# Cross attention's normalised values move from their PSUM bank to an SBUF tile

**Profile.** One profiled execution on the slowest core, in us unless ns is written; L12 is line 12 of the kernel. 1 busy time (PEld: TensorE's weight loads), 2 busy tenths in 40 slices (PEclk: granted clock), 3 DMA queues, 4 the chain that ended last, 5 costly groups with the idle time before them and its releaser, 6 DMA issues. The chain is left out here.

```text
span 3582.4 us, 57656 instructions
## 1 busy us (share of the span) xinstructions
PE 3150.9 (88%) x17440; PEld 2309.3 (64%) x17440; DVE 2383.5 (67%) x4323; ACT 1937.2 (54%) x4463; POOL 1309.5 (37%) x1170
## 2 busy tenths in 40 slices
PE   6999999879489999999999999999937999990699
PEld 4777777657366666666666666666625888770487
DVE  7888888657456666666666666666766665776753
ACT  4677777645345555544455554445433335777763
POOL 3333333324245555555555555555521110000000
PEclk9999999989789999999999999999978999995899
DMA  1111111033321111111111111111034455879674
GB/s 63 39 35 31 31 31 34 29 114 123 101 49 47 46 32 48 42 35 48 40 45 45 32 48 38 39 47 41 16 149 162 141 174 190 277 275 365 241 258 153
DMA packets 286100, 336.09 MB, mean 94 GB/s; under 512 B 137616, under 2 KB 162192, under 8 KB 284304
## 3 DMA queue, kind: packets, MB, share of 16 engines
q1 hardware_dynamic: 281072, 313.58, 28.1%
q0 software_dynamic: 4896, 20.97, 1.5%
HBM read 221.22 MB, written 113.25 MB: 93 GB/s over the span
## 5 line engine op out<-in xcount | busy, mean ns | idle before, releaser
L1483 DVE TENSOR_REDUCE b_neg_max<-b_max 112x1 fp32r<-112x750 f32 x512 | 480.8, 939 | 404.1 <-PE b_max L1286 400.4
L1568 POOL TENSOR_TENSOR b_summed<-b_summed,b_expo 125x448 f32<-125x448 f32 x512 | 615.4, 1202 | 341.2 <-ACT b_expo L1395 317.1
L1395 ACT ACTIVATE b_expo<-b_score 125x448 f32<-125x448 f32 x768 | 406.4, 543 | 507.3 <-PE b_score L1306 495.8
L1320 PE MATMUL b_pv<-b_expo,b_v 125*64 125x224 f32 x3072 | 346.9, 361 | 0.0
L1286 PE MATMUL b_max<-b_k_split,b_q_twice 128*112 128x512 f32 (+1 forms) x1024 | 299.3, 374 | 41.1 <-DVE b_neg_max L1483 39.7
L1306 PE MATMUL b_score<-b_q_twice,b_k_split 128*125 128x448 f32 x768 | 296.8, 386 | 28.6 <-ACT b_expo L1395 28.5
L711 POOL TENSOR_TENSOR a_prob<-a_prob,a_inv_total 112x448 f32<-112x448 f32 (+1 forms) x128 | 164.8, 1309 | 346.4 <-DVE a_inv_total L637 346.4
L1306 PE MATMUL b_score<-b_q_max,b_k_max 128*125 128x448 f32 x768 | 281.0, 366 | 0.0
L1320 PEld LDWEIGHTS b_pv<-b_expo,b_v 125*64 125x64 f32 x3072 | 197.8, 136 | 114.3 <-issue 61.2
L1286 PEld LDWEIGHTS b_max<-b_k_split,b_q_twice 128*112 128x112 f32 x1024 | 146.4, 176 | 181.5 <-DVE b_neg_max L1483 111.7
L75 PE MATMUL d_prod<-f_wd_high,f_d_ot_high 128*128 128x512 f32 x336 | 132.7, 395 | 123.1 <-DVE f_d_ot_low L2442 123.1
(11 more groups left out here) (314 smaller groups left out, 8529.4 us busy)
## 6 DMA issues: line engine op xcount, KB each, us to landing
b_q<-qn SPq DMA_DIRECT2D x512, 56.0 KB, 2.0
b_craw<-in_ctx_t_dram SPq DMA_DIRECT2D x96, 250.0 KB, 2.7
gate<-f_g_out SPq DMA_DIRECT2D x84, 256.0 KB, 2.0
f_g_in<-gate SPq DMA_DIRECT2D x42, 512.0 KB, 4.2
up<-f_g_out SPq DMA_DIRECT2D x72, 256.0 KB, 2.4
f_o_u<-up SPq DMA_DIRECT2D x36, 512.0 KB, 8.5
f_d_p<-gated SPq DMA_DIRECT2D x72, 256.0 KB, 4.5
f_d_u<-up SPq DMA_DIRECT2D x72, 256.0 KB, 4.8
```

Source lines behind the costliest of these rows:

```text
L1320: m = pe.matmul(pv_bank[u % 2][h * XD:(h + 1) * XD, 0:SEQ], v[:, t, j, :], expo[place(u, t)][:, h * SEQ:(h + 1) * SEQ], start=t == 0, stop ...
L1395: act.activation(expo[place(u, t)][:, :], score_bank[t % 2][0:CW, 0:2 * SEQ], ACT.Exp).then_inc(exp_done, 1)
L1483: dve.tensor_reduce(neg_max[:, s:s + 1], max_bank[0:TQ, 0:CTX], AX.X, ALU.max, negate=True).then_inc(max_done, 1)
L1568: pool.tensor_tensor(summed[u % 2][:, :], first_[:, :], second[:, :], ALU.add).then_inc(summed_done, 1)
```

**Starting point.**

| | us |
|---|---|
| median of 3 runs (3584.09 to 3585.94) | 3585.12 |
| the profiled execution's own time | 3584.09 |
| its span | 3582.4 |
| TensorE matmuls busy | 3150.9 (88%) |
| VectorE busy | 2383.5 (67%) |
| ScalarE busy | 1937.2 (54%) |
| GpSimd busy | 1309.5 (37%) |

**Computes.**

```python
q = rmsnorm(q, q_norm_w)
k = rmsnorm(k, k_norm_w)
scores = jnp.einsum('bkgqd,bksd->bkgqs', q, k)
attn = jax.nn.softmax(scores.astype(jnp.float32), axis=-1).astype(q.dtype)
out = jnp.einsum('bkgqs,bksd->bkgqd', attn, v)
out = out.reshape(B, H, S_q, D).transpose(0, 2, 1, 3).reshape(B, S_q, H * D)
return out @ wo.T
```

**Change tried.** The quotient is written to a new SBUF tile `attn` instead of over the values in PSUM. The intermediate product of totals and reciprocals goes to the SBUF tile `excess` instead of over the totals in PSUM. The high and low halves read `attn`. TensorE may reuse a bank once the quotient is formed (`attn_done`), no longer once the low half is (`attn_low`). There is one `attn` tile, so the quotient waits for the low half of the unit before.

```diff
--- before.py
+++ after.py
@@ -1032,6 +1032,7 @@
         summed = [sb(f"summed{i}", [CW, 2 * SEQ]) for i in range(2)]
         recip = sb("recip", [P, SEQ])
         excess = sb("excess", [P, SEQ])
+        attn = sb("attn", [P, SEQ])
         attnt = pair("attnt", [P, NWO, SEQ])
         xres = sb("xres", [TQ, NQ, D])
         xout = sb("xout", [TQ, NQ, D])
@@ -1315,7 +1316,7 @@
                 if t == 0 and u % 4 == 0:
                     pe.wait_ge(v_done, at(b, 2, j // 2 + 1))
                 if t == 0:
-                    wait(pe, attn_low, at(b, U, u - 1))
+                    wait(pe, attn_done, at(b, U, u - 1))
                 for h in range(2):
                     m = pe.matmul(pv_bank[u % 2][h * XD:(h + 1) * XD, 0:SEQ], v[:, t, j, :],
                                   expo[place(u, t)][:, h * SEQ:(h + 1) * SEQ], start=t == 0, stop=t == CT - 1)
@@ -1404,7 +1405,7 @@
                 act.wait_ge(attn_done, at(b, U, u + 1))
                 if u % 4 == 0:
                     wait(act, wo_done, at(b - 1, 4, 2 * (u // 4) + 2))
-                act.activation(attnt[0][:, u, :], pv_bank[u % 2][:, 0:SEQ], ACT.Copy).then_inc(attn_high, 1)
+                act.activation(attnt[0][:, u, :], attn[:, :], ACT.Copy).then_inc(attn_high, 1)
 
             def split_values(b, half):
                 act.wait_ge(kv_raw, at(b, CT, CT))
@@ -1491,14 +1492,15 @@
 
             def quotients(b, u, _):
                 dve.wait_ge(recip_done, at(b, U, u + 1))
-                values, sums = pv_bank[u % 2][:, 0:SEQ], pv_bank[u % 2][:, SEQ:2 * SEQ]
-                own.done(dve.tensor_tensor(sums, sums, recip[:, :], ALU.mult))
-                own.done(dve.scalar_tensor_tensor(excess[:, :], sums, -2.0, recip[:, :], ALU.add, ALU.mult))
-                dve.scalar_tensor_tensor(values, excess[:, :], -1.0, values, ALU.mult, ALU.mult).then_inc(attn_done, 1)
+                own.done(dve.tensor_tensor(excess[:, :], pv_bank[u % 2][:, SEQ:2 * SEQ], recip[:, :], ALU.mult))
+                own.done(dve.scalar_tensor_tensor(excess[:, :], excess[:, :], -2.0, recip[:, :], ALU.add, ALU.mult))
+                wait(dve, attn_low, at(b, U, u))
+                dve.scalar_tensor_tensor(attn[:, :], excess[:, :], -1.0, pv_bank[u % 2][:, 0:SEQ], ALU.mult,
+                                         ALU.mult).then_inc(attn_done, 1)
 
             def low_attn(b, u, _):
                 dve.wait_ge(attn_high, at(b, U, u + 1))
-                dve.tensor_tensor(attnt[1][:, u, :], pv_bank[u % 2][:, 0:SEQ], bits(attnt[0][:, u, :]), ALU.subtract).then_inc(attn_low, 1)
+                dve.tensor_tensor(attnt[1][:, u, :], attn[:, :], bits(attnt[0][:, u, :]), ALU.subtract).then_inc(attn_low, 1)
 
             def residual(b, n):
                 half, q, i = output_step(n)
```

**Estimate beforehand.** TensorE was taken to set the pace in cross attention, busy 340.65 of 360 us. Of 11.5 us lost on VectorE and ScalarE little reaches it: 3585.1 + about 1.5 = 3586.6 us, 8 in 10 between 3577 and 3596 us.

**After the run.** Run time went up by 1.4%.

The changed kernel takes 3635.14 us (median) against 3585.24 us of the kernel before, measured beside it: a ratio of 1.0135, interval 1.0122 to 1.0147. It is 49.9 us slower; the forecast was 3586.6 us with a range up to 3596. One of the four timed runs of the changed kernel took 4748.68 us at a granted clock of 0.63; the ratio and its interval leave it out, and the median of the other three is 3634.47 us.

A forecast was written before the change was run, and what follows sets the result against it.

The forecast's parts named there:

- the price of two SBUF operands: VectorE's excess pass and low half in cross attention: at most about +25 ns each, 50 ns x 128 = 6.4 us.
- VectorE and GpSimd reading SBUF at once: Cross attention: may lengthen the mean of GpSimd's sums too; most is hidden, since they wait for exponentials anyway; no size given.
- the share that reaches the end: Of 11.5 us lost on VectorE and ScalarE, an eighth to a quarter reaches TensorE: 1.5 to 3 us.
- TensorE's total wait: TensorE's only wait on VectorE worth naming, for the maxima: 60.9 us in 960 us over 121 instructions.
- the earlier release of the bank: Values bank in cross attention, released by the product, not the low half: removes a wait that costs nothing now.
- ScalarE's pass from SBUF: ScalarE reads the 224-column quotient from SBUF: 392 ns against 352 ns from PSUM, +40 ns x 128 = 5.1 us.
- The strongest way to the other side: Leaving PSUM shortens the chain; a tenth of the maxima wait (about 9 us) returns: 3576 us; faster by over 0.2% 0.12.

**Why the prediction was wrong.**

**The main cause.** The change took the last PSUM operand out of VectorE's excess pass, the second of the three passes that form the quotient. With both operands in SBUF the pass waits for the end of the GpSimd pass that runs, for two of three held passes a sum of exponentials of about 1150 ns, for the third a low half of the context of about 1280 ns: its mean went from 392 to 860 ns with the minimum unchanged at 391. It stands in VectorE's list ahead of the row maxima of the next unit, which TensorE waits for. Moving that one product to SBUF and nothing else took 3631.8 us against 3586.9, 45 of the 49.9 us; moving it back to PSUM in the changed kernel took 3586.3 us, no loss at all; and with all GpSimd passes of the stage cut to 8 columns the changed kernel's pass took 392 ns again, and the kernel 3573.2 us.

**The step that failed** is the price of two SBUF operands, put at about +25 ns a pass, or 6.4 us for both passes. It measured +468 ns on the excess pass and +250 ns on the low half, 92 us of VectorE. The forecast did name VectorE and GpSimd reading SBUF at once, but only as a possible lengthening of GpSimd's sums, and priced nothing for VectorE. The 25 ns came from the key-scaling pass of 512 columns, 712 ns against 687 ns for one with an operand in PSUM. That mean was the wrong reading, for it shows one side of the collision only, and watered down: the median key scaling takes 685 ns, no longer than with an operand in PSUM, and nine of the 54 that took 856 to 872 ns lift the mean. In the kernel before, the key scaling and GpSimd's sums, one by one (minimum/median/maximum ns):

```profile
L1460 DVE TENSOR_TENSOR b_kn<-b_kv,b_k_root x54: 680/685/872, 1172.3 to 2003.6; 125x512 f32<-125x512 f32 x54
...
L1568 POOL TENSOR_TENSOR b_summed<-b_summed,b_expo x298: 1134/1149/3117, 1122.7 to 2077.7; 125x448 f32<-125x448 f32 x149
```

and its timeline around the key scaling (start us, us):

```profile
1172.34 1.29 DVE L1460 TENSOR_TENSOR b_kn<-b_kv,b_k_root 125x512 f32<-125x512 f32 x2
...
1173.58 4.33 POOL L1568 TENSOR_TENSOR b_summed<-b_summed,b_expo 125x448 f32<-125x448 f32 x2 [1.75 <-ACT b_expo L1395]
1174.40 1.28 DVE L1460 TENSOR_TENSOR b_kn<-b_kv,b_k_root 125x512 f32<-125x512 f32 x2
...
1178.23 2.36 POOL L1568 TENSOR_TENSOR b_summed<-b_summed,b_expo 125x448 f32<-125x448 f32 x2 [0.32 <-ACT b_expo L1395]
...
1179.54 0.39 DVE L1496 SCALAR_TENSOR_TENSOR b_excess<-b_pv,b_recip 128x224 f32<-128x224 f32 x1
...
1180.27 1.48 DVE L1460 TENSOR_TENSOR b_kn<-b_kv,b_k_root 125x512 f32<-125x512 f32 x2
```

Two sums take 2.36 us undisturbed and 4.33 us here: the key scaling, whose operands both lie in SBUF, was still running as the first sum began, and GpSimd waited. It let the second pair, begun 0.8 us later, go first as well, and the held sum ends 1.0 us after that pair; the same happens nine times in this stretch, with sums of 3094 to 3117 ns. Why the second pair went first isn't shown. Where GpSimd was first, at 1180.27, the pair of key-scaling passes took 1.48 instead of 1.28 us, as only 0.3 us of the sum was left. The excess pass at 1179.54 runs beside a sum at its 0.39 us, since one operand is in PSUM. All of this stood in the trace of the kernel before: the longest time, not the mean, gave it away.

The Trainium skill, page "SBUF — State Buffer", section "Who interferes with whom", says that a VectorE instruction with two SBUF inputs contends with a GpSimd instruction that reads SBUF. The Trainium skill says on the same page, "SBUF — State Buffer", section "SBUF: two separate sides", that whichever of the two starts first holds the ports they share for the whole instruction, while the other fully blocks. The trace agrees on the full block, from both sides: held excess passes end 0.24 to 0.26 us after a GpSimd pass, and a held sum took 3117 ns instead of 1149. On who goes first it agrees only in part, by the starts in the profile. In the kernel after, the low half below began 0.11 us after the second of these two sums, which began at 1136.05, and wasn't held; the two sums took 2.86 us, the second of them 1.49:

```profile
1134.68 2.86 POOL L1570 TENSOR_TENSOR b_summed<-b_summed,b_expo 125x448 f32<-125x448 f32 x2
...
1136.16 0.38 DVE L1503 TENSOR_TENSOR b_attnt_low<-b_attn,b_attnt_high 128x224 fp32r<-128x224 f32 x1
```

**The second miss** is the share that reaches the end. The forecast charged an eighth to a quarter of whatever VectorE and ScalarE lose, and named the low half as the pass on the path. The low half is hidden whole: with the product back in PSUM it took 768 ns instead of 392, and the kernel was no slower. The excess pass, which the forecast did not single out, pays: with it issued twice in the kernel before, an even 430 ns more per unit, the kernel took 28.5 us longer, half of what VectorE lost; of the uneven waits that the product in SBUF alone makes, 60 us, three quarters were paid. Even the 92 us at the forecast's own shares would have given 12 to 23 us and not 49.9. TensorE's total wait (60.9 us in 960) was a poor measure of slack, since it says how long TensorE waits now and not how much later a pass may end before TensorE waits longer.

**What held.** That TensorE's value matmuls never found it idle, so the earlier release of the bank could give nothing: with the release and without the product in SBUF the kernel took 3586.3 us. ScalarE's pass from SBUF was forecast at +40 ns and measured +31 (352 to 383), with no effect on the end. The strongest way to the other side, a shorter chain outside PSUM, did not appear: the passes that now write SBUF instead of PSUM gain 8 or 9 ns each (377 to 368, 395 to 387).

**What to carry to other kernels.**

Where GpSimd works beside VectorE, count the SBUF tensor operands of each VectorE pass before moving one out of PSUM: one in PSUM may be what lets the two engines overlap. Look for the collision in the minimum and maximum of both engines' passes, since the mean of one shows it only when that one comes second. Then price the delay at its place in the engine's list: ahead of a result that TensorE waits for it is paid, ahead of VectorE's own idle time it is free.

**What the runs showed of the hardware.**

- A VectorE pass of 224 columns with both tensors in SBUF, held by a GpSimd pass, ended 0.24 to 0.26 us after it; alone it took 391 ns. One of 512 columns, alone 685 ns, ended 0.55 us after it. So about 0.14 us of either pass goes by while it waits.
- A VectorE pass with one tensor in SBUF and one in PSUM is not held, even when it writes SBUF: 367 to 370 ns over 72 passes, 63 of them begun during a GpSimd pass.
- The hold goes both ways: a GpSimd sum that found VectorE's key scaling first took up to 3117 ns instead of 1149.
- Which of the two goes first doesn't follow from the starts in the profile alone: 18 low halves begun 0.10 to 0.12 us after a sum took 382 to 383 ns and the sum was held, while nine excess passes begun 0.08 to 0.09 us after a sum were held to its end (1292 to 1305 ns).
